# Two cross-attention stages with heads of 64: values stored by context row, probabilities ordered by key and then head

## The edit

It changes the order in which the values lie in memory and, to match, the order of the 616 columns of `soft`. In memory the values now stand as (unit, context row, 8 heads x 128): one row of 1024 numbers for each context row, with no cut at a batch's end. A store of a "v" job is then one transfer of [rows, 512] and one of `KeysAhead` is [rows, 1024]. A batch's values are 77 whole rows, which read as (key, head) in order; so `soft` becomes [128, 77 keys, 8 heads] in place of [128, 8 heads, 77 keys]. The loads still read 616 consecutive rows of 128 numbers. The engines' instructions and their order stay, but three of them walk `soft` otherwise: `shift` writes and `row_sums` reads with a step of 8 numbers (32 bytes) along the keys, and `weigh` now runs through the eight inverse sums in its innermost step, where before it held one of them for 77 columns.

```diff
 def load_values(sp, kept, out, g, u, sem):
-    src = kept["vals"][g, u, :, :]
+    src = kept["vals"][u, NKEY * g:NKEY * (g + 1), :].rearrange("k (h d) -> (k h) d", d=P)
...
-        soft = [sb(f"soft{i}", [P, U, NK]) for i in range(4)]
+        soft = [sb(f"soft{i}", [P, NK, U]) for i in range(4)]
...
+        first_row = NK * 4 * ready
...
-            dve.tensor_tensor(soft[n % 4][:, :, :].rearrange("p (r j) k -> p r j k", r=2), score_ps, top,
+            dve.tensor_tensor(soft[n % 4][:, :, :].rearrange("p k (r j) -> p r j k", r=2), score_ps, top,
                               ALU.subtract).then_inc(shifted, 1)
...
-            dve.tensor_reduce(rsum[n % 2][:, :], soft[n % 4][:, :, :], AX_X, ALU.add).then_inc(sum_ready, 1)
+            dve.tensor_reduce(rsum[n % 2][:, :], soft[n % 4][:, :, :].rearrange("p k h -> p h k"), AX_X, ALU.add).then_inc(sum_ready, 1)
...
-                act.wait_ge(v_stored[i % S], 16 * sum(len(places[k]) for k in range(i % S, i, S)))
+                act.wait_ge(v_stored[i % S], 16 * (i // S))
...
-            pool.tensor_tensor(tile, tile, rinv[n % 2][:, :].unsqueeze(2).to_broadcast([P, U, NK]),
+            pool.tensor_tensor(tile, tile, rinv[n % 2][:, :].unsqueeze(1).to_broadcast([P, NK, U]),
                                ALU.mult).then_inc(probs_ready, 1)
...
-                    for p0, p1, batch, k0, k1 in places[k]:
-                        sp.dma_start(kept["vals"][batch, c // 2, :, :].rearrange("(h k) d -> k h d", k=NK)[k0:k1, c % 2 * 4:c % 2 * 4 + 4, :],
-                                     staged[k % S][p0:p1, :].rearrange("p (h d) -> p h d", h=4)).then_inc(v_stored[k % S], 16)
+                    row, m = max(P * f, first_row), P * f + rows_of(f)
+                    sp.dma_start(kept["vals"][c // 2, row:m, 512 * (c % 2):512 * (c % 2) + 512],
+                                 staged[k % S][row - P * f:m - P * f, :]).then_inc(v_stored[k % S], 16)
...
-            for p0, p1, batch, k0, k1 in flat_segments(lo, lo + m):
-                sp.dma_start(self.kept["vals"][batch, u, :, :].rearrange("(h k) d -> k h d", k=NKEY)[k0:k1, :, :],
-                             self.vals[k % self.sets][p0:p1, f, :].rearrange("p (h d) -> p h d", h=8)
-                             ).then_inc(self.stored[k % self.sets], 16)
+            sp.dma_start(self.kept["vals"][u, lo:lo + m, :], self.vals[k % self.sets][0:m, f, :]).then_inc(self.stored[k % self.sets], 16)
```

More of the change, by code:

```diff
@@ L509, in chunk_of @@
         def chunk_of(n, c):
-            return soft[n % 4][:, :, :].rearrange("p h k -> p (h k)")[:, c * P:min((c + 1) * P, U * NK)]
+            return soft[n % 4][:, :, :].rearrange("p k h -> p (k h)")[:, c * P:min((c + 1) * P, U * NK)]
         def turn_unit(pe, n):
@@ L576, in _ @@
                         for i in range(min(S, k + 1)):
-                            sp.wait_ge(v_stored[i], 16 * sum(len(places[m]) for m in range(i, k + 1, S)))
+                            sp.wait_ge(v_stored[i], 16 * len(range(i, k + 1, S)))
                         for g in range(begun, whole):
@@ L2408, in act @@
             if what == "k" and j == 0 and i >= self.sets:
-                act.wait_ge(self.stored[i % self.sets], 16 * 7 * (i // self.sets))
+                act.wait_ge(self.stored[i % self.sets], 16 * 4 * (i // self.sets))
             act.wait_ge(self.made, n + 1)
@@ L2427, in sp_piece @@
             lo, m = self.rows(t, f)
-            for p0, p1, batch, k0, k1 in flat_segments(lo, lo + m):
-                sp.dma_start(self.kept["vals"][batch, u, :, :].rearrange("(h k) d -> k h d", k=NKEY)[k0:k1, :, :],
-                             self.vals[k % self.sets][p0:p1, f, :].rearrange("p (h d) -> p h d", h=8)
-                             ).then_inc(self.stored[k % self.sets], 16)
+            sp.dma_start(self.kept["vals"][u, lo:lo + m, :], self.vals[k % self.sets][0:m, f, :]).then_inc(self.stored[k % self.sets], 16)
     def sp_end(self, sp):
         for i in range(self.sets):
-            sp.wait_ge(self.stored[i], 16 * 7 * len(self.pieces[i::self.sets]))
+            sp.wait_ge(self.stored[i], 16 * 4 * len(self.pieces[i::self.sets]))
 def route(nc, net, name, E, capacity, routed, logits, beside=None, first=0, lead=0, chosen=None, gates_first=False):
@@ L3498, in build @@
         kept1, kept3 = (dict(keys=nc.dram_tensor(f"{n}_keys", (NTURN, units, P, 8, 4, NKEY), F32).ap(),
-                             vals=nc.dram_tensor(f"{n}_vals", (NBATCH, units, U_KEYS, P), F32).ap())
+                             vals=nc.dram_tensor(f"{n}_vals", (units, NBATCH * NKEY, 8 * P), F32).ap())
                         for n, units in (("L1", 2), ("L3", 1)))
```

6 lines of the change are left out of this document (2 added, 4 removed).

## The computation

```python
q = (x @ Wq).reshape(B, Nq, HEADS, 64).transpose(0, 2, 1, 3)
k = (context @ Wk).reshape(B, Nc, HEADS, 64).transpose(0, 2, 1, 3)
v = (context @ Wv).reshape(B, Nc, HEADS, 64).transpose(0, 2, 1, 3)
attn = softmax(einsum('bhid,bhjd->bhij', q, k) * 64 ** -0.5)
out = einsum('bhij,bhjd->bhid', attn, v)          # Nc = 77 keys per batch
return out.transpose(0, 2, 1, 3).reshape(B, Nq, HEADS * 64) @ Wo + bo
```

## Where the time went without the edit

| | us |
|---|---|
| median of 3 runs | 2443.43 |
| profiled execution | 2437.58, span 2435.8 |
| busy in the span: TensorE / VectorE / ScalarE / GpSimd | 1943.6 / 1473.6 / 1107.7 / 989.4 |
| L1x, from its first exponential to its end | 479 to 866 |
| L3x, from its first exponential to its end | 1748 to 1918 |

### Profiler output for the unedited kernel

One profiled execution on the slowest core, in us unless ns is written; L12 is line 12 of the kernel. 1 busy time (PEld: TensorE's weight loads), 2 busy tenths in 40 slices (PEclk: granted clock), 3 DMA queues, 4 the chain that ended last, 5 costly groups with the idle time before them and its releaser, 6 DMA issues. The chain is left out here.

```text
span 2435.8 us, 36647 instructions
## 1 busy us (share of the span) xinstructions
PE 1943.6 (80%) x12867; PEld 1342.1 (55%) x12867; DVE 1473.6 (60%) x3572; ACT 1107.7 (45%) x2291; POOL 989.4 (41%) x886
## 2 busy tenths in 40 slices
PE   5887799699879876853494889889479688889998
PEld 3666499566656544421393556556366366654443
DVE  6996522356657555978213885511497389966775
ACT  4886444345435332324241566423135277644442
POOL 3544165354434215646375752072585100112332
PEclk9997899899989888965697899789799799999999
DMA  3000488433434227988693100343252200002221
GB/s 111 1 2 5 153 251 250 112 105 109 125 87 133 79 77 226 317 257 292 204 330 90 28 14 1 118 124 112 74 185 80 76 2 2 2 36 75 79 79 48
DMA packets 249850, 270.88 MB, mean 111 GB/s; under 512 B 24654, under 2 KB 189047, under 8 KB 246553
## 3 DMA queue, kind: packets, MB, share of 16 engines
q1 hardware_dynamic: 225798, 206.26, 26.9%
q0 software_dynamic: 23872, 62.29, 9.2%
HBM read 178.29 MB, written 90.18 MB: 110 GB/s over the span
## 5 line engine op out<-in xcount | busy, mean ns | idle before, releaser
L454 POOL TENSOR_TENSOR L1x_soft<-L1x_soft,L1x_rinv 128x616 f32<-128x616 f32 x64 | 77.7, 1216 | 185.3 <-DVE L1x_rinv L379 185.0
L2155 ACT ACTIVATE L3f_hT<-banks,L3f_b 128x512 f32<-128x512 f32 x128 | 87.9, 687 | 137.4 <-PE banks L2174 130.6
L2187 PE MATMUL banks<-L3f_hT,L3f_w 128*128 128x512 f32 x256 | 121.4, 598 | 0.0
L2100 DVE TENSOR_TENSOR L3f_hT<-L3f_hT,L3f_spread 128x512 f32<-128x512 f32 x128 | 99.7, 803 | 35.1 <-ACT L3f_hT L2155 32.7
L2174 PE MATMUL banks<-L3f_xT,L3f_w 128*128 128x512 f32 x256 | 120.1, 593 | 0.6 <-PEq L729 0.6
L2690 POOL DMA_INDIRECT L0e_rows<-xn_rows,L0f_token_of x78 | 77.9, 999 | 103.8 <-issue 66.5
L377 DVE TENSOR_REDUCE L1x_rsum<-L1x_soft 128x8 f32<-128x616 f32 x64 | 50.7, 792 | 107.6 <-ACT L1x_soft L416 91.1
L886 POOL TENSOR_TENSOR L0x_soft<-L0x_soft,L0x_rinv 128x1232 f32<-128x1232 f32 x32 | 71.9, 2247 | 100.6 <-DVE L0x_rinv L811 100.6
L3009 ACT ACTIVATE L0e_hT<-banks,L0e_w 128x256 f32<-128x256 f32 x156 | 69.0, 473 | 91.3 <-PE banks L3052 91.3
L2690 POOL DMA_INDIRECT L1h_rows<-xn_rows,L1f_token_of x72 | 74.1, 1029 | 82.1 <-POOLq L2445 50.5
L3363 POOL DMA_INDIRECT L1o_hid<-mixed,L1f_token_of x72 | 71.8, 997 | 59.4 <-POOLq L3188 35.8
(11 more groups left out here) (598 smaller groups left out, 5711.1 us busy)
## 6 DMA issues: line engine op xcount, KB each, us to landing
hidden<-L1h_hid SPq DMA_DIRECT2D x24, 768.0 KB, 4.6
L0e_w<-in_L0f_w SPq DMA_DIRECT2D x39, 320.0 KB, 4.0
L1x_vals<-L_vals SPq DMA_DIRECT2D x44, 256.0 KB
L0e_w<-in_L0f_w SPq DMA_DIRECT2D x39, 258.0 KB, 3.4
mixed<-L1m_out SPq DMA_DIRECT2D x32, 256.0 KB, 4.1
L3f_spread<-L3f_gates SPq DMA_DIRECT2D x8, 1024.0 KB, 7.4
L_vals<-L1x_staged SPq DMA_DIRECT2D x44, 154.0 KB
L3x_keys<-L_keys SPq DMA_DIRECT2D x5, 1232.0 KB, 7.1
```

Of the source, the lines that this page charges most:

```text
L454: pool.tensor_tensor(tile, tile, rinv[n % 2][:, :].unsqueeze(2).to_broadcast([P, U, NK]), ALU.mult).then_inc(probs_ready, 1)
L2100: dve.tensor_tensor(tile, tile, spread[t % 2][:, e, :], ALU.mult).then_inc(weighed, 1)
L2155: act.activation(hT[m % 3][:, c, :], hid_bank[(FC * m + c) % 4][:, :], ACT.Relu, bias=b1[:, FC * e + c:FC * e + c + 1]).then_inc(hid_out, 1)
L2187: last = pe.matmul(bank[:, :], w2[:, e, c, :], hT[m % 3][:, c, :], start=False, stop=(e == E - 1 and c == FC - 1))
```

## Forecast, written ahead of the run

TensorE bounds L1x where fed, with slow one-engine stores stalling turns; VectorE bounds L3x turns. L1x -25.5, L3x +2.5 and mixing -9 give -32, 2405.6 profiled; plus 5.85 for the median, 2411 us, range 2378 to 2438.

## Measured

New time over old: 0.9889, so faster.

2416.05 us median (2411.45 to 2424.34, 4 runs) against 2443.87 (2443.33 to 2445.16, 4 runs): ratio 0.9889, 95% interval 0.9862 to 0.9916. The profiled execution took 2416.36 us against 2437.58, 21.2 less. The forecast was 2411.

A forecast was written before the change was run, and what follows sets the result against it.

The forecast's parts named there:

- L3x: Stage L3x: strided steps add 16 us in turns 0 to 4 and 0.5 in turn 5, last turn -14; sum +2.5.
- late rounds: L1x rounds where `shift` and `row_sums` fall late: 4 us added for the stage, bounds 0 to 15.
- the mixing stage: Stage L1m: three whole stores per piece save 4 us in the first and 5 in the second; -9, bounds -2 and -13.
- Stores in L1x: In L1x, whole 128-row stores at about 300 GB/s end ScalarE's wait; turns 1, 3, 4 and 6 save 36.3 us.
- Steps on VectorE: 32-byte steps in `shift` and `row_sums` cost 0.85 us per unit together, making each about 1.22 us.
- Strides for nothing: Rival on VectorE: a 32-byte step is as fast as none, so -62, 2381 us; chance 0.13.
- stores that still hold L1x: Rival in L1x: SyncE still waits on stores, half of the 36.3 us stays; -14, 2429 us; chance 0.12.
- VectorE as the bound at twice the price: Rival in L1x and L3x: strides cost 1.7 us per unit, VectorE becomes the bound; +6 to +8, 2451 us; chance 0.08.

The follow-up runs named there:

- the run of the stores alone: Changed kernel with `soft` back in its old order on every engine, keeping stores and loads by context row; 2379.34 us, ratio 0.9737 to the kernel before.
- the 127 rows: Changed kernel with each 128-row store split into 127 rows and 1, same bytes, 2 KB runs and places; 2909.03 us in one run.
- the two runs with cut stores: Changed kernel with v jobs' stores cut at batches' ends again: 2427.72 us with 2 KB runs, 2471.82 us with each row in four 512-byte runs.
- the price by step: Changed kernel with `shift` and `row_sums` walking `soft` in steps of 4, 8, 16 and 32 bytes by unit; 2403.29 us in one run.

## Review

### Why the prediction was right, point by point

| | before | after | forecast | measured | stores | steps |
|---|---|---|---|---|---|---|
| L1x | 386.5 | 372.4 | -25.5 | -14.1 | -38.4 | +24.3 |
| L3x | 169.2 | 167.8 | +2.5 | -1.4 | -16.3 | +14.8 |
| L1m up to the next stage's start | 127.2 | 115.1 | -9 | -12.1 | | |
| all else | | | 0 | +6.4 | | |
| profiled execution | 2437.58 | 2416.36 | -32 | -21.2 | | |

("Stores" is the run of the stores alone against before, "steps" the changed kernel against that run.) The medians moved by 27.8, between the two; the changed kernel's four runs spread over 13 us, and the 6.4 us are within that: 5.0 of them lie behind L3x, where the two kernels have the same instructions.

*How much of the hit is luck.* In the profiled executions, for which the sum was made, the forecast was 2405.6 and the result 2416.4: 10.8 us off, of which L1x makes 11.4 (the late rounds below above all) and all else 6.4, with L3x and the mixing stage 7.0 the other way. The median came out within 5 us of 2411 because the 5.85 us by which the median stood above the profiled execution before were added, and in the changed kernel it stands 0.3 below. The mechanisms hold one by one; that the sum came so near does not show it.

*Stores in L1x.* Foreseen -36.3, measured -38.4. The floor for the odd turns was 45.3, not 46.28: turn 1 of before, from which I took it, had lost a little itself. The cause named, one memory engine, is shown by the 127 rows; the effect was not the row count's alone, as the two runs with cut stores showed.

*Steps on VectorE.* Foreseen +0.85 us per unit from rows 5, measured 0.485 + 0.473 = 0.96, with the same price from 16 bytes on. (The first pair of rows 5, called a sum there, is a maximum over four times 24 numbers; its price per number served all the same: 0.69 ns foreseen, 0.78 measured.)

*Late rounds, the mis-sized term.* "4 us for the stage (0 to 15)" measured 16.7: turns 0 to 6 of the changed kernel less those of the stores alone are 2.4, 3.5, 3.5, 1.8, 1.8, 1.8 and 1.8. VectorE has 6 us to spare in a turn, but its two steps stand in the loop from scores to free score banks, and a share of them always shows; turns 1 and 2 lost some clock besides (0.97 and 0.96). Turn 7 lost 7.6 us (foreseen 6.8): eight units at 0.96 are 7.7, so nothing else is needed, and no run shows a share of the longer `weigh` in it.

*L3x.* Turns 1 and 4 came out at 19.7 (20 to 21 foreseen), `weigh` at 1.49 (1.5), the last stretch at 20.1 (22.3). The stage's -1.4 for +2.5 is made of errors that partly cancel: turns 0 to 4 grew by 11.4 us together (16 foreseen), turns 5 and 6 by 2.7 (0.5), and the last turn gave 15.5 up to the last addition (14).

*The mixing stage.* Foreseen -9, measured -12.1: the stage itself gave 6.2 us and the time from its end to the next stage's start 5.9. The prediction had 4 for the first piece and 5 for the second, but did not say by what wait the second would be felt: the next stage's weight loads stand in SyncE's queue behind it. VectorE's idle time in the stage, which was to go, fell from 26.0 to 19.5 us; the 7.25 of rows 13 is gone, and one of 3.87 stands a little behind the first piece's stores.

*A view misread.* Rows 3 were said to show stores that hold SyncE for 22.94 us. In the changed kernel four stores of half the transfers have a row of 16.32 us at 649.92: such a row spans the waits between its stores. Rows 2 and 4 carried the point; rows 3 did not. Rows 8 are of the same kind; what the end of L3x lost is shown by rows 9 and by the run of the stores alone, whose last turn takes 17.5 us for 35.4. In the mixing stage, with nothing to wait for in between, the same kind of row did tell the truth (16.06, then 3.35).

*The rivals.* Strides for nothing fell by the price by step; stores that still hold L1x fell by the wait that is gone; VectorE as the bound at twice the price did not come, though at 0.96 us the steps already took 39 of the 67 us that stores and mixing stage gave.

### What to carry to other kernels

Before changing a layout, look at the row counts of its transfers: a count that no number from 2 to 16 divides put a store on one engine here (73 and 127 rows), and splitting it in sixteens gave what the layout gave to within 2 us, without the layout's price. A stepped walk over 4-byte numbers was priced by bytes of step (8 free, 16 full, on VectorE); give it to the engine with time to spare. Do not count on an engine's idle share to hide an added 0.5 us when the instruction stands in the loop that frees another engine's banks: here a part of it always showed.

### What the runs showed that was not expected

GpSimd's write with a step of 32 bytes costs 0.10 us for 616 numbers and VectorE's 0.48. One memory engine moved about 22 GB/s of 512-byte runs and 25 to 26 of 2 KB runs; with the same cut stores ScalarE waited 62.5 us for the one and 13.0 for the other.
